# An LSTM step with one input gate as a sigmoid, read together with a forget gate from one PSUM bank

**Trace summary.** The page is one execution under the profiler, slowest core; times in us unless marked ns, Lnnn a source line. Parts: engine busy times, 40 slices in busy tenths (PEclk is TensorE's granted clock), DMA queues, the critical chain, the costliest instruction groups (busy, mean ns, idle before and its releaser), DMA issues.

```text
span 477.9 us, 31908 instructions
## 1 busy us (share of the span) xinstructions
PE 460.6 (96%) x13131; PEld 420.0 (88%) x13144; DVE 382.1 (80%) x2796; ACT 270.6 (57%) x2122; POOL 7.3 (2%) x19
## 2 busy tenths in 40 slices
PE   8999999999999999999999999999999999999986
PEld 5988989889898898989889898998989889898885
DVE  6788788887787887788887787887788887787886
ACT  3656565565655656565565655656565565655553
POOL 6000000000000000000000000000000000000000
PEclk9999999999999999999999999999999999999999
DMA  7000010000000001010000001001010000000000
GB/s 232 15 5 5 3 27 5 15 16 4 26 5 26 4 5 27 3 27 4 14 16 4 26 5 27 3 5 27 3 27 4 16 15 4 15 5 16 3 5 25
DMA packets 5954, 8.62 MB, mean 18 GB/s; under 512 B 656, under 2 KB 5040, under 8 KB 5808
## 3 DMA queue, kind: packets, MB, share of 16 engines
q1 hardware_dynamic: 5600, 6.42, 4.6%
q10 hardware_dynamic: 208, 0.15, 0.1%
HBM read 4.48 MB, written 2.10 MB: 14 GB/s over the span
## 4 chain that ended last, share of the span: by engine, by line
PE 89%; DVE 4%; ACT 4%; issue 1%; DMA 1%; SPq 0%; DVEq 0%
PE ig_ps L892 33%; PE fo_ps L892 20%; PE ig_ps L792 10%; PE f_ps L892 7%; PE ig_ps L897 5%; PE fo_ps L792 4%; PE side_ps L810 3%; PE f_ps L792 2%; DVE H_hi L531 2%; ACT scan_in L350 1%; PE f_ps L897 1%; PE fo_ps L897 1%; DMA wh_sb<-in_L_cond_Wh_dram 1%; ACT so L354 1%; PE ig_ps L804 1%
## 5 line engine op out<-in xcount | busy, mean ns | idle before, releaser
L892 PE MATMUL ig_ps<-H_hi,wh_hi 128*128 128x32 f16 x2550 | 243.6, 180 | 0.0
L892 PE MATMUL ig_ps<-H_hi,wh_lo 128*128 128x32 f16 x2550 | 242.8, 180 | 0.0
L892 PE MATMUL fo_ps<-H_hi,wh_hi 128*128 128x32 f16 x1020 | 158.3, 186 | 10.9 <-DVE H_hi L531 7.7
L892 PEld LDWEIGHTS ig_ps<-H_hi,wh_hi 128*128 128x128 f16 x2550 | 166.6, 96 | 0.0
L892 PEld LDWEIGHTS ig_ps<-H_hi,wh_lo 128*128 128x128 f16 x2550 | 155.5, 96 | 0.0
L892 PE MATMUL fo_ps<-H_hi,wh_lo 128*128 128x32 f16 x1020 | 151.7, 180 | 0.0
L892 PE MATMUL ig_ps<-H_lo,wh_hi 128*128 128x32 f16 x1275 | 147.6, 176 | 0.0
L346 ACT ACTIVATE forget<-fo_ps 128x8 f32<-128x8 f32 x255 | 45.3, 178 | 174.1 <-PE fo_ps L897 174.1
L897 PE MATMUL ig_ps<-H_lo,wh_hi 128*128 128x8 f16 x1275 | 140.8, 167 | 0.0
L892 PEld LDWEIGHTS fo_ps<-H_hi,wh_hi 128*128 128x128 f16 x1020 | 84.4, 95 | 47.4 <-DVE H_hi L531 40.9
L350 ACT ACTIVATE scan_in<-ig_ps 128x16 f32<-128x16 f32 x510 | 99.7, 195 | 18.2
(11 more groups left out here) (150 smaller groups left out, 1185.3 us busy)
## 6 DMA issues: line engine op xcount, KB each, us to landing
out_dram<-o_sb SPq DMA_DIRECT2D x16, 128.0 KB, 2.3
x_in<-in_x_dram SPq DMA_DIRECT2D x15, 128.0 KB, 2.7
wh_sb<-in_L_cond_Wh_dram SPq DMA_DIRECT2D x4, 256.0 KB, 4.2
wx_sb<-in_L_cond_Wx_dram SPq DMA_DIRECT2D x2, 512.0 KB, 7.1
w_sb<-in_L_cond_weight_dram SPq DMA_DIRECT2D x1, 256.0 KB, 7.5
x_in<-in_x_dram ACTq DMA_DIRECT2D x1, 128.0 KB, 5.5
bias_rows<-in_L_cond_b_dram ACTq DMA_DIRECT2D x3, 4.0 KB
cond_sb<-in_cond_dram ACTq DMA_DIRECT2D x1, 8.0 KB
```

The lines of the kernel that those rows point to most:

```text
L892: return nc.tensor.matmul(to[:, window, :], w[:, k, cols], part[k][:, s % WIN], start=False, stop=True, skip_group_check=True)
```

**Old kernel.**

| | before |
|---|---|
| time, median of 3 runs | 479.79 us (479.72 to 480.76) |
| time of the profiled execution | 479.69 us |
| its span | 477.9 us |
| TensorE matmuls busy | 460.6 us (96%) |
| VectorE busy | 382.1 us (80%) |
| ScalarE busy | 270.6 us (57%) |
| chain that ended last | PE 89%, DVE 4%, ACT 4%, issue 1%, DMA 1% |

**Task.**

```python
def step(carry, xw_t):                     # N = 8 sequences, H = 256, 256 steps, h0 = cond, c0 = 0
    prev_h, prev_c = carry
    a = xw_t + prev_h @ Wh                 # xw_t = x_t @ Wx + b, 4 gates of 256
    i = sigmoid(a[:, :H]);      f = sigmoid(a[:, H:2*H])
    o = sigmoid(a[:, 2*H:3*H]); g = tanh(a[:, 3*H:])
    next_c = f * prev_c + i * g
    next_h = o * tanh(next_c)
    return (next_h, next_c), next_h

x = x + lstm(x, cond, Wx, Wh, b)
ys = cond / 16
d = rsqrt((ys * ys) @ (w * w) + 1e-8)
x = x + ((x * ys[:, None, :]) @ w) * d[:, None, :]
```

**Patch.** For half 0 the input gate becomes a real sigmoid. Its sums move from the bank `ig_ps[q][0]` to `f1_ps`, beside the forget gate of half 1, and one activation reads both, 16 elements wide; `g` of half 0 is then read alone. TensorE's last products of half 0 go in the order forget, input, g. Its cell is a scan of two elements per sequence, 16 wide where it was 24, and no longer doubled. The zeroing of `f1_ps` covers twice as many columns, and the input products of a block are spread over its steps in another order. `Wh` is loaded in two DMAs where there were four, with two maxima over 1024 columns for four over 512. The weights and bias of this gate are no longer halved.

```diff
@@ ScalarE, step
-                for h in HALVES:
-                    act.wait_ge(f_summed[h], t)
-                    nc.scalar.activation(forget[r][:, h], gate_f(q, h)[:, s, :], ACT.Sigmoid,
-                                         scale=unscale_reg).then_inc(forget_ready[h], 1)
-                for h in HALVES:
-                    act.wait_ge(ig_summed[h], t)
-                    nc.scalar.activation(gates_of(scan_in[r], h), ig_ps[q][h][:, 0:2, s, :], ACT.Tanh,
-                                         scale=unscale_reg).then_inc(cell1_terms if h == 1 else ig0_ready, 1)
+                act.wait_ge(f0_summed, t)
+                nc.scalar.activation(forget0[r][:], gate_f(q, 0)[:, s, :], ACT.Sigmoid,
+                                     scale=unscale_reg).then_inc(forget0_ready, 1)
+                act.wait_ge(f1_i0_summed, t)
+                nc.scalar.activation(half0[r][:, 0:2, 0:2 * N:2], f1_ps[:, q:4:2, s, :], ACT.Sigmoid,
+                                     scale=unscale_reg).then_inc(f1_i0_ready, 1)
+                act.wait_ge(g0_summed, t)
+                nc.scalar.activation(half0[r][:, 2, 1:2 * N:2], ig_ps[q][0][:, 0, s, :], ACT.Tanh,
+                                     scale=unscale_reg).then_inc(g0_ready, 1)
+                act.wait_ge(ig1_summed, t)
+                nc.scalar.activation(gates_of(scan_in[r], 1), ig_ps[q][1][:, 0:2, s, :], ACT.Tanh,
+                                     scale=unscale_reg).then_inc(cell1_terms, 1)
@@ VectorE, kept
-                dve.wait_ge(forget_ready[0], t)
-                nc.vector.tensor_tensor(slot(scan_in[r][:, 0, 1], 2), forget[r][:, 0], slot(old[0], 2),
+                dve.wait_ge(forget0_ready, t)
+                nc.vector.tensor_tensor(half0[r][:, 1, 1:2 * N:2], forget0[r][:], cell_slot(t - 1, 0),
                                         ALU.mult).then_inc(kept0_ready, 1)
-                dve.wait_ge(forget_ready[1], t)
-                nc.vector.tensor_tensor(slot(scan_in[r][:, 1, 1], 2), forget[r][:, 1], slot(old[1], 2),
+                dve.wait_ge(f1_i0_ready, t)
+                nc.vector.tensor_tensor(slot(scan_in[r][:, 1, 1], 2), half0[r][:, 0, 0:2 * N:2], cell_slot(t - 1, 1),
                                         ALU.mult).then_inc(cell1_terms, 1)
@@ VectorE, cell
-                nc.vector.tensor_tensor_scan(cell_at(t, h), scan_in[r][:, h, 0], scan_in[r][:, h, 1], 0.0,
-                                             ALU.mult, ALU.add).then_inc(c_ready[h], 1)
+                if h == 0:
+                    nc.vector.tensor_tensor_scan(cell_at(t, 0)[:, 0:2 * N], half0[r][:, 2], half0[r][:, 1], 0.0,
+                                                 ALU.mult, ALU.add).then_inc(c_ready[0], 1)
+                    return
+                nc.vector.tensor_tensor_scan(cell_at(t, 1), scan_in[r][:, 1, 0], scan_in[r][:, 1, 1], 0.0,
+                                             ALU.mult, ALU.add).then_inc(c_ready[1], 1)
@@ VectorE, step
-                    nc.vector.memset(f1_ps[:, 1 - n % 2, part], 0.0).then_inc(f1_zeroed, 1)
+                    nc.vector.memset(f1_ps[:, 1 - n % 2:4:2, part], 0.0).then_inc(f1_zeroed, 1)
@@ TensorE, recurrence
-                for h in HALVES:
-                    last_product(F, h).then_inc(f_summed[h], 1)
-
-                for gate in (G, I):
-                    lo(gate, 0, 0)
-                last_product(G, 0)
-                last_product(I, 0).then_inc(ig_summed[0], 1)
+                last_product(F, 0).then_inc(f0_summed, 1)
+                last_product(F, 1)
+                lo(I, 0, 0)
+                last_product(I, 0).then_inc(f1_i0_summed, 1)
+                lo(G, 0, 0)
+                last_product(G, 0).then_inc(g0_summed, 1)
@@ SyncE and VectorE, ahead of the steps
-                for part in range(2):
-                    cols = slice(part * G4 // 2, (part + 1) * G4 // 2)
-                    sp.dma_start(wh_sb[:, k, cols], Wh[k * P:(k + 1) * P, cols]).then_inc(wh_loaded[k][part], 16)
+                sp.dma_start(wh_sb[:, k, :], Wh[k * P:(k + 1) * P, :]).then_inc(wh_loaded[k], 16)
...
+            for k in range(KC):
+                dve.wait_ge(wh_loaded[k], 16)
+                nc.vector.tensor_reduce(chunk_max[:, k:k + 1], wh_sb[:, k, :], AX.X, ALU.max,
+                                        apply_absolute_value=True).then_inc(chunk_max_ready, 1)
```

More of the change, by code:

```diff
@@ L23 @@
 WARM_UPS = (7, 1, 1)
-FILL = {0: 3, 10: 3, 19: 7, 29: 13, 39: 8, 49: 8, 59: 9, 69: 8, 79: 13, 89: 6, 99: 5, 109: 13, 119: 8, 129: 7, 139: 9, 149: 8, 159: 13, 169: 6, 179: 5, 189: 13, 199: 8, 209: 7, 219: 9, 229: 8, 239: 13, 249: 10}
+FILL = {10: 4, 19: 7, 29: 13, 39: 8, 49: 8, 59: 9, 69: 8, 79: 13, 89: 6, 99: 5, 109: 13, 119: 8, 129: 7, 139: 9, 149: 8, 159: 13, 169: 6, 179: 5, 189: 13, 199: 8, 209: 7, 219: 9, 229: 8, 239: 13, 249: 10}
 def lstm_modulated_residual(
@@ L86, in lstm_modulated_residual @@
         first_sigmoid = sb("first_sigmoid", [1, P])
-        chunk_max = sb("chunk_max", [P, 2 * KC])
+        chunk_max = sb("chunk_max", [P, KC])
         row_max = sb("row_max", [P, 1])
@@ L119, in lstm_modulated_residual @@
         scan_in = [sb(f"scan_in{q}", [P, KC, 2, SLOTS * N]) for q in range(2)]
-        forget = [sb(f"forget{q}", [P, KC, N]) for q in range(2)]
+        forget0 = [sb(f"forget0{q}", [P, N]) for q in range(2)]
+        half0 = [sb(f"half0{q}", [P, 3, 2 * N]) for q in range(2)]
         so0 = [sb(f"so0{q}", [P, N]) for q in range(2)]
@@ L163, in lstm_modulated_residual @@
         wx_loaded = [sem(f"wx_loaded{k}") for k in range(KC)]
-        wh_loaded = [[sem(f"wh_loaded{k}{part}") for part in range(2)] for k in range(KC)]
+        wh_loaded = [sem(f"wh_loaded{k}") for k in range(KC)]
         b_loaded = sem("b_loaded")
@@ L213, in lstm_modulated_residual @@
         pool_prep = sem("pool_prep")
-        f_summed = [sem(f"f_summed{h}") for h in HALVES]
+        f0_summed = sem("f0_summed")
+        f1_i0_summed = sem("f1_i0_summed")
         f1_zeroed = sem("f1_zeroed")
-        ig_summed = [sem(f"ig_summed{h}") for h in HALVES]
+        g0_summed = sem("g0_summed")
+        ig1_summed = sem("ig1_summed")
         o_summed = [sem(f"o_summed{h}") for h in HALVES]
-        forget_ready = [sem(f"forget_ready{h}") for h in HALVES]
+        forget0_ready = sem("forget0_ready")
+        f1_i0_ready = sem("f1_i0_ready")
         kept0_ready = sem("kept0_ready")
-        ig0_ready = sem("ig0_ready")
+        g0_ready = sem("g0_ready")
         cell1_terms = sem("cell1_terms")
@@ L261, in lstm_modulated_residual, with cell_slot @@
         tc = [[tc0[q][:], slot(state_in[q], 2)] for q in range(2)]
+        def cell_slot(t, h):
+            return cell_at(t, h)[:, 1:2 * N:2] if h == 0 else slot(cell_at(t, h), 2)
+        CELL_SCALE = (1.0, 0.5)
         def gates_of(scan, h):
@@ L357, in step @@
                     act.wait_ge(c_ready[h], t + 1)
-                    nc.scalar.activation(tc[r][h], slot(cell_at(t, h), 2), ACT.Tanh,
-                                         scale=0.5).then_inc(tc_ready[h], 1)
+                    nc.scalar.activation(tc[r][h], cell_slot(t, h), ACT.Tanh,
+                                         scale=CELL_SCALE[h]).then_inc(tc_ready[h], 1)
                 side(n, s)
@@ L363, in first_gates @@
                 act.wait_ge(first_ig_summed[h], 1)
-                nc.scalar.activation(gates_of(scan_in[0], h), ig_ps[0][h][:, 0:2, 0, :],
-                                     ACT.Tanh).then_inc(cell1_terms if h == 1 else ig0_ready, 1)
+                if h == 0:
+                    nc.scalar.activation(half0[0][:, 1, 0:2 * N:2], f1_ps[:, 2, 0, :], ACT.Sigmoid)
+                    nc.scalar.activation(half0[0][:, 2, 1:2 * N:2], ig_ps[0][0][:, 0, 0, :], ACT.Tanh).then_inc(g0_ready, 1)
+                else:
+                    nc.scalar.activation(gates_of(scan_in[0], 1), ig_ps[0][1][:, 0:2, 0, :],
+                                         ACT.Tanh).then_inc(cell1_terms, 1)
             def rescale_f(h):
@@ L374, in first_tanh @@
                 act.wait_ge(c_ready[h], 1)
-                nc.scalar.activation(tc[0][h], slot(cell_at(0, h), 2), ACT.Tanh, scale=0.5).then_inc(tc_ready[h], 1)
+                nc.scalar.activation(tc[0][h], cell_slot(0, h), ACT.Tanh, scale=CELL_SCALE[h]).then_inc(tc_ready[h], 1)
             def first_o(h):
@@ L383, in halve_wx @@
                 act.wait_ge(wx_loaded[k], 16)
-                nc.scalar.mul(wx_sb[:, k, 0:HID], wx_sb[:, k, 0:HID], 0.5).then_inc(wx_halved[k], 1)
+                nc.scalar.mul(wx_sb[:, k, P:HID], wx_sb[:, k, P:HID], 0.5).then_inc(wx_halved[k], 1)
             x0_turned = xT_ps.rearrange("p (k t s) -> p k t s", k=KC, s=N)
@@ L402, in _ @@
             act.wait_ge(scale_ready, 1)
-            nc.scalar.mul(wh_hi[:, :, 0:HID], wh_sb[:, :, 0:HID], scale_i[:]).then_inc(i_hi_ready, 1)
+            nc.scalar.mul(wh_hi[:, :, 0:P], wh_sb[:, :, 0:P], scale_w[:])
```

(90 more changed lines are left out.)

**Forecast.** Steps bound by a wait chain mostly on TensorE, both halves' loops closing within about 10 ns; -1.9 (steps) + 0.3 (zeroing) + 0.6 (ahead of steps) = -1.0 us, to 478.8 us; range 475.8 to 481.3 us.

**Effect.** About level: a run takes 0.18% more time than it did.

The changed kernel takes 480.31 us (median of 21 runs, 479.89 to 481.61) against 479.79 us (median of 21 runs of the kernel before). The ratio is 1.0018, with a 95% interval of 1.0010 to 1.0026: it is slower by 0.5 to 1.2 us. The profiled execution took 480.57 us with a span of 478.8 us, against 479.69 and 477.9 us.

The account below looks back on a forecast made before the run.

Parts of the forecast that it names:

- The shorter scan saves 10 to 25 ns in half 0: First scan of a step, on VectorE: 16 elements fewer at an estimated 3 ns at most each save 10 to 25 ns.
- The second scan moves up with the first: Half 1's scan, starting behind half 0's, gains the same 10 to 25 ns; its ig activation ends some 20 ns before it.
- 5 to 10 ns a step are gained: Net gain expected in each of 255 steps after the give-backs: 5 to 10 ns, 1.3 to 2.5 us in all.
- The later second kept: Half 1's forget gate, read 16 wide after two more matmuls, ends about 20 ns later; up to 15 ns may reach the scan.
- The prediction's way to a slower kernel: Later second kept delays the scan by all its shortening saves; zeroing and prologue costs remain: 481.0 us; slower had chance 0.26.
- The zeroing costs up to 1 us: Zeroing 64 columns for 32, just ahead of H_hi: about 30 ns in 56 steps, up to 1 us; +0.3 us in the sum.
- Wider maxima and the extra activations cost 0.6 us: Ahead of the steps: last maximum, over 1024 columns, takes about 1.25 for 0.69 us; with extra activations about 0.6 us lost.

**Why the prediction was wrong.**

The prediction was 478.8 us, 1 us faster; the kernel became 0.5 us slower by the medians, 0.9 us by the spans. Its range held the time, but its direction was wrong. **The main cause of the measured outcome is the load of Wh in two DMAs. The Wx loads are then issued about 1 us sooner and ahead of the load of block 0 of x, which lands at 9.36 instead of 7.95 us, TensorE stands idle 1.22 us for it, and the first hidden state comes 0.83 us later (15.52 instead of 14.69 us). The steps themselves neither gained nor lost: 1791.7 ns each before and after.** With Wh in two loads as the only change, the kernel before became slower, from 479.95 to 482.06 us, part of that by a lower clock; its one run at full clock took 480.72 us. With Wh in four loads put back, and all else changed, the first hidden state came at 14.70 us and the span of the profiled execution was 477.9 us again, but the median over eleven runs, 479.98 us, is too near both kernels to show by itself what was won back.

- *The shorter scan saves 10 to 25 ns in half 0.* Right: 217 to 199 ns. With two matmuls of half 1 left out in both kernels, so that half 1 no longer held the step, a step took 1786.2 ns with the old cell and 1770.9 ns with the new one. The Trainium skill, "DVE: opcode table, instruction layouts, handler registers and perf-mode slots", section 6 (Datapath and trigger behaviour), says that the built-in scan runs at half throughput. The trace agrees: 8 elements less took 17.4 ns less, 2.2 ns each, where a maximum over 512 columns more took 526 ns more (1212 for 686 ns), 1.03 ns each.
- *The second scan moves up with the first, since it starts behind it and its inputs have some 20 ns to spare.* This is the step that failed. In the kernel before, counted from half 0's write of `H_hi`, the activation that reads input gate and g of half 1 ends at 1516.3 ns, and VectorE starts 31 ns after an activation that it waits for, so 1547.7 ns was the earliest for the second scan; it started at 1548.1. There was no slack. I had compared the end of the activation with the start of the scan and left out the passage from one engine to the other, which the same rows show everywhere (forget ends at 1099.9, kept starts at 1131.5). Both conditions fell on the same instant, and the chain of waits named one.
- *So 5 to 10 ns a step are gained.* Measured: none. Half 1's loop (its `H_hi`, the matmuls down to its input gate and g, their activation, its scan, the tanh, `H_hi` again) holds nothing that the change shortens, and takes 1791.7 ns in both kernels. Its event times agree to within 1 ns. Half 0's loop took 1786.2 ns already, so all that the change took off it came out as TensorE waiting for half 1: the 10th and 11th matmul of a step start 5.7 and 16.4 ns later after half 0's `H_hi` than before.
- *The later second kept (forget gate times old cell, of half 1) may cost up to 15 ns.* It started 20 ns later in the step, but 17 of these are the same wait on TensorE. From the first kept to the scan it is 198 ns where it was 200, so it delays nothing. The prediction's way to a slower kernel, this delay eating up the scan's gain, came near the measured time (481.0 us, where its own terms add up to anything from 480.7 to 481.4), but not by its mechanism.
- *The zeroing costs up to 1 us.* It took 112 ns where it took 85, in 56 steps, and these steps are no longer than the others (1791.7 ns on average).
- *Wider maxima and the extra activations cost 0.6 us ahead of the steps.* The size came near (0.83 us) by luck, for the mechanism was wrong. Wh landed sooner (at 5.97 instead of 7.75 us), the maxima ended at 7.4 instead of 8.5 us, and the extra activations are in the kernel with four loads as well, whose profiled execution lost nothing in its span. The prediction left out what the same change of DMAs does to the loads issued behind Wh, and to the one on the other queue. The Trainium skill, "DMA: Bandwidth & Descriptors", section "Issuing engines are not separate DMA queues", says that DMAs run on the same 16 DMA engines and interleave, whichever engine starts them. The trace agrees: the x load, issued on ScalarE's queue at the same 2.41 us in both, took 7.0 instead of 5.5 us once Wx on SyncE's queue had been issued 1 us sooner, at 1.65 instead of 2.64 us. No run moves Wx by itself, so that it is Wx, and not the larger pieces of Wh, is read from the order of the issues. With this x load issued 1 us sooner as well, ahead of Wx again, x was turned at 7.79 us, and the kernel took 479.50 us.

How the sum went: the prediction had -1.9 us in the steps, +0.3 us for the zeroing and +0.6 us ahead of them. Measured by the traces are 0, 0 and +0.8 us.

What stays open is the split of the timed difference. The medians differ by 0.5 us, the ratio gives 0.9 us, and single runs of either kernel scatter over 1.7 to 2.7 us, so the 0.8 us is read from the traces, and from the kernel before with the two loads alone, which was slower by 0.8 to 2.5 us. With Wh in four loads and all else changed, the kernel was still slower than the kernel before by 0 to 0.9 us, though their profiled executions have the same span. So a share of the rest of the change in the measured outcome is not excluded.

**What to carry to other kernels.**

Where two loops share engines, shortening one is worth nothing until the other's own length is known. Count each loop from its own event, engine by engine, and include the passage between engines (31 to 34 ns here); if one loop's intervals hold nothing that the change touches, the step can't fall below that loop. Ask of a changed DMA not when it lands itself, but what is issued sooner behind it and which load on another queue then lands later, and what stands behind that load in the consumer's order.

**What the runs showed of the hardware.**

- TensorE pays for a wait beyond the wait itself. Its fp16 matmuls of 32 columns, each with its own weights, start 25 ns apart, but the next one after a matmul that had to wait starts 39 ns later (224.5 and 263.2 ns, and 470.0 and 509.0 ns in the changed kernel). Turning the almost met wait for half 1 into a real one added 6 ns of wait and 11 ns of this kind.
- The same instructions can run in slightly different rhythms. Before and after the change, a block of 16 steps takes 28.667 us. With block 0 of x loaded sooner and not one instruction of the steps changed, it took 28.63 us, 2 ns less a step, in the profiled execution. Why isn't known; over 254 steps it makes 0.6 us, as much as the effect under study.
- Idle time of TensorE ahead of the steps can cost more than its length. With Wh in two loads in the kernel before, TensorE did nothing from 7.4 to 9.5 us and the granted clock was 0.50, that is 1.2 GHz, from 12 to about 15 us; the first hidden state came 2.3 us later than before, though x was turned only 0.9 us later. In the profiled execution of the changed kernel TensorE was busy 0.88 us in the same stretch and the clock stayed at 1.00. Of its 21 runs, the 14 with a mean granted clock of 0.999 or more have a median of 480.10 us, the 7 with 0.995 or 0.996 one of 481.28 us.
- Fewer matmuls can also meet a lower clock: without two of the 48 recurrent matmuls of a step in the kernel before, the granted clock fell to 1.2 GHz four times, which cost the 1.4 us that the shorter steps had brought. All ten runs of it had a mean granted clock of 0.984 to 0.996, where 14 of 27 runs of the kernel before had 0.998 or more.
